# Gated cross-attention: score, K, O, Q in each step, x1 in x2's parts, K laid by ScalarE

**Profile.** The page is one execution under the profiler, slowest core; times in us unless marked ns, Lnnn a source line. Parts: engine busy times, 40 slices in busy tenths (PEclk is TensorE's granted clock), DMA queues, the critical chain, the costliest instruction groups (busy, mean ns, idle before and its releaser), DMA issues.

```text
span 283.8 us, 7842 instructions
## 1 busy us (share of the span) xinstructions
PE 265.7 (94%) x3124; PEld 216.1 (76%) x3124; DVE 244.4 (86%) x370; ACT 133.9 (47%) x271; POOL 113.1 (40%) x118
## 2 busy tenths in 40 slices
PE   6979997999999598999999999999999999598995
PEld 6858786888888486888878887788878877486775
DVE  2689997998672999999999999999999699998883
ACT  5456878736852059220870149320880118136410
POOL 3029513122850287305941278305932039012731
PEclk9999999999999899999999999999999999989999
DMA  6997761612466334354617235264315220140413
GB/s 212 388 323 260 176 202 40 140 49 79 161 209 151 104 122 148 95 126 148 203 49 190 77 130 164 79 142 148 116 46 125 87 74 3 73 79 2 148 38 111
DMA packets 57830, 37.03 MB, mean 130 GB/s; under 512 B 35920, under 2 KB 45392, under 8 KB 57808
## 3 DMA queue, kind: packets, MB, share of 16 engines
q1 hardware_dynamic: 57808, 36.73, 43.3%
HBM read 25.71 MB, written 11.01 MB: 129 GB/s over the span
## 4 chain that ended last, share of the span: by engine, by line
DVE 39%; PE 26%; DMA 14%; issue 13%; SPq 4%; ACT 2%; DVEq 1%; POOL 1%; POOLq 0%; ACTq 0%
PE acc L479 22%; DVE xa_parts L953 5%; DVE stats L972 5%; DMA out<-late 5%; DVE q_pad L1063 4%; DMA v_scratch<-v_or_norm 4%; DVE late L1156 3%; DMA late<-wv_t 2%; DVE spread L1119 2%; DMA raw_spare<-wo_t 2%; DVE x_parts L953 2%; SPq L380 2%; DVE q_t L1048 2%; DVE k_t L1032 2%; DVE v_or_norm L1025 1%
## 5 line engine op out<-in xcount | busy, mean ns | idle before, releaser
L479 PE MATMUL acc<-wf_parts,x_parts 128*128 128x512 f32 (+1 forms) x204 | 47.2, 382 | 2.8 <-DVE x_parts L953 2.0
L1320 POOL TENSOR_TENSOR rstd<-var_eps,minus_half 128x1 f32<-128x1 f32 (+1 forms) x24 | 20.8, 868 | 68.7 <-DVE var_eps L983 68.3
L479 PEld LDWEIGHTS acc<-wf_parts,x_parts 128*128 128x128 f32 x204 | 36.3, 189 | 11.8 <-DVE x_parts L953 3.7
L479 PE MATMUL acc<-wo_parts,xa_parts 128*128 128x512 f32 x168 | 42.6, 407 | 2.6 <-DVE xa_parts L953 1.7
L818 ACT ACTIVATE late<-attn_ps 32x256 f32<-32x256 f32 x108 | 40.6, 376 | 3.2 <-PE attn_ps L636 0.8
L479 PEld LDWEIGHTS acc<-wo_parts,xa_parts 128*128 128x128 f32 x168 | 31.9, 194 | 10.5 <-DVE xa_parts L953 2.5
L479 PE MATMUL acc<-wq_parts,xa_parts 128*128 128x512 f32 x144 | 35.6, 404 | 3.1 <-DVE xa_parts L953 3.1
L479 PEld LDWEIGHTS acc<-wq_parts,xa_parts 128*128 128x128 f32 x144 | 28.1, 196 | 9.6 <-DVE xa_parts L953 3.6
L479 PE MATMUL acc<-wv_parts,ctx_parts 128*128 128x512 f32 x144 | 34.9, 395 | 0.0
L479 PE MATMUL acc<-wk_parts,ctx_parts 128*128 128x512 f32 x144 | 34.0, 391 | 0.0
L1359 POOL TENSOR_TENSOR spread<-probs_t,same_token 128x768 f32<-128x768 f32 x6 | 8.8, 1469 | 56.2 <-DVE probs_t L1102 56.2
(11 more groups left out here) (122 smaller groups left out, 444.8 us busy)
## 6 DMA issues: line engine op xcount, KB each, us to landing
x_norm<-x SPq DMA_DIRECT2D x8, 512.0 KB, 4.9
v_scratch<-v_or_norm SPq DMA_DIRECT2D x8, 512.0 KB, 3.1
v_keys<-v_scratch SPq DMA_DIRECT2D x16, 256.0 KB, 3.7
x_res<-x SPq DMA_DIRECT2D x8, 512.0 KB, 3.5
ctx_raw<-ctx_t SPq DMA_DIRECT2D x7, 512.0 KB, 4.9
out<-late SPq DMA_DIRECT2D x13, 256.0 KB, 2.5
x_scratch<-raw_spare SPq DMA_DIRECT2D x5, 512.0 KB, 3.0
raw_spare<-x_scratch SPq DMA_DIRECT2D x20, 128.0 KB, 2.6
```

Source lines behind the costliest of these rows:

```text
L479: last = pe.matmul(dst, left(a, k), right(b, k), start=(n == 0), stop=(n == len(terms) - 1))
L1320: nc.gpsimd.tensor_tensor(rstd[which][:, t], var_eps[which][:, t], minus_half[:, t], ALU.pow).then_inc(n_rstd[which], count)
```

**Timings so far.**

- median of three runs: 285.47 us
- profiled execution, its own time: 285.54 us
- its span, first to last instruction: 283.8 us
- TensorE (matmul) busy: 265.7 us, 94%
- VectorE busy: 244.4 us, 86%
- ScalarE busy: 133.9 us, 47%
- GpSimd busy: 113.1 us, 40%
- mean granted TensorE clock: 0.988
- starts of the O layer in two steady steps: 151.89 and 184.07 us

**Computes.**

```python
# x, ctx: (4, 512, 512) fp32; H = 16 heads of HD = 32; attention is over the heads of one token
Q = (layernorm(x) @ Wq.T + bq).reshape(4, 512, 16, 32)
K = (ctx @ Wk.T + bk).reshape(4, 512, 16, 32)
V = (ctx @ Wv.T + bv).reshape(4, 512, 16, 32)
score = einsum('bshd,bsgd->bshg', Q, K)          # 16 x 16 for each token
attn = einsum('bshg,bsgd->bshd', softmax(score), V).reshape(4, 512, 512)
x = x + tanh(g_xattn[0]) * (attn @ Wo.T + bo)
x = x + tanh(g_ffn[0]) * (layernorm(x) @ (weight * scale_weight[:, None]).T + bias)
```

**Patch.** In steady steps TensorE does score, K, O, Q instead of score, O, K, Q; x1 of the chunks from 3 on is put in x2's parts. K's bias and layout move from one VectorE operation to 16 activations, VectorE turns K ahead of the spread and of the O residual, and x2's statistics are taken for both tiles together, ahead of the next chunk's first norm. ScalarE normalizes x2 ahead of the next x1 and makes ctx's high part ahead of attn's. GpSimd makes x2's two roots as one operation and does its row additions behind the padded queries. The output store is issued ahead of V's load. K's layer waits for the low part of ctx only when it uses it.

```diff
--- before.py
+++ after.py
@@ -300,7 +300,7 @@
 
         def x1_parts(c):
 
-            return spare_parts if final(c) else xa_parts
+            return xa_parts if isinstance(c, int) and c < FIRST_BOUNCED else x2_parts
 
         def ctx_of(c):
 
@@ -451,9 +451,10 @@
                     load_x_quads(i + 2)
                 if exists(i + 1):
                     save_v(i + 1)
-                    load_v(i + 1)
                 if exists(i - 1) and not late_f(i - 1):
                     save_y(i - 1)
+                if exists(i + 1):
+                    load_v(i + 1)
 
             steps(sp, sync_step, ahead=3)
 
@@ -498,9 +499,9 @@
                         if a == LO and low_ready:
                             low_ready(j)
                         if b == LO:
-                            pe.wait_ge(w_lo, pieces_to(n, j))
                             if within and j == pieces - 1:
                                 within()
+                            pe.wait_ge(w_lo, pieces_to(n, j))
                         for t in range(TILES):
                             for k in ks:
                                 ends = j == pieces - 1 and b == LO and k == ks[-1]
@@ -549,9 +550,12 @@
                            lambda t: pe.wait_ge(x1_lo, TILES * c + t + 1))
 
             def k_layer(c, prev="v", tiles=range(TILES)):
-                if 0 in tiles:
-                    pe.wait_ge(ctx_lo, 2 * (c + 1))
-                rows_layer(ctx_of(c), "wk", k_mm, lambda t: bank_free(prev, c - 1, t), whole("k", c), tiles=tiles)
+                def high_ready(t):
+                    if t == 0:
+                        pe.wait_ge(ctx_hi, 2 * (c + 1))
+                    bank_free(prev, c - 1, t)
+                rows_layer(ctx_of(c), "wk", k_mm, high_ready, whole("k", c),
+                           lambda t: pe.wait_ge(ctx_lo, 2 * (c + 1)), tiles)
 
             def first_k_layer():
                 def ctx_low(j):
@@ -685,8 +689,8 @@
                     v_layer(2, "q", (1,))
                     pe.wait_ge(w_lo, pieces_to(WF, 1))
                     return f_layer(0, "o", 0)
+                k_layer(i + 1)
                 o_layer(i - 1)
-                k_layer(i + 1)
                 q_layer(i + 1)
                 attend(i)
                 if late_f(i - 1):
@@ -725,17 +729,18 @@
             def x1_high(c):
 
                 def free(t):
-                    if final(c):
-                        return
-                    if exists(c - 2) and not first(c - 2):
-                        act.wait_ge(o_mm, TILES * (c - 1))
+                    if by_pe(c):
+                        reached(act, q_mm, 2 * c)
                     else:
-                        reached(act, q_mm, 2 * c)
+                        act.wait_ge(f_mm, TILES * (c - 2))
                 turned_hi(x1_parts(c), x1_turned, x1_hi, c, free, x1_source(c))
 
             def x2_high(c, tiles=range(TILES)):
                 def free(t):
-                    reached(act, f_mm, TILES * (c - 1) + t + 1 if isinstance(c, int) and c > 0 else TILES * c)
+                    if exists(c + 2) and not first(c):
+                        act.wait_ge(q_mm, TILES * (c + 3))
+                    elif not first(c):
+                        act.wait_ge(f_mm, TILES * (c - 1) + t + 1)
                 turned_hi(x2_parts, x2_turned, x2_hi, c, free, x2_source(c), tiles)
 
             def ctx_high(c):
@@ -828,10 +833,10 @@
 
             def attn_high(c, tile):
 
-                if tile == 0 and late_f(c - 1):
+                if tile == 0 and first(c - 1):
+                    act.wait_ge(q_mm, TILES * (c + 2))
+                elif tile == 0 and not first(c):
                     act.wait_ge(o_mm, TILES * c)
-                elif tile == 0 and not first(c):
-                    act.wait_ge(q_mm, TILES * (c + 2) if exists(c + 1) else TILES * CHUNKS)
                 if final(c):
                     act.wait_ge(a_out, MOVES * c - QH + MOVES // 2 * (tile + 1))
                     act.wait_ge(a_out_dve, QH + MOVES // 2 * (tile + 1))
@@ -898,10 +903,10 @@
                 x2_apply(0, 1)
                 x2_high(0)
                 x1_apply(3)
+                ctx_high(3)
                 attn_copy(1, (1, 2, 3))
                 attn_high(1, 0)
                 attn_high(1, 1)
-                ctx_high(3)
 
             def last_softmax_step(i):
 
@@ -927,10 +932,11 @@
                     return x2_high(i - 1)
                 exp(i)
                 x1_high(i + 1)
+                k_bias(i + 1)
+                x2_apply(i - 1, 0)
+                x2_apply(i - 1, 1)
                 if exists(i + 2):
                     x1_apply(i + 2)
-                x2_apply(i - 1, 0)
-                x2_apply(i - 1, 1)
                 if late_f(i - 1):
                     attn_copy(i, (0, 1))
                     x2_high(i - 1)
@@ -938,10 +944,10 @@
                 else:
                     x2_high(i - 1)
                     attn_copy(i)
+                if exists(i + 2):
+                    ctx_high(i + 2)
                 attn_high(i, 0)
                 attn_high(i, 1)
-                if exists(i + 2):
-                    ctx_high(i + 2)
 
             steps(act, scalar_step)
 
@@ -971,14 +977,14 @@
                     dve.wait_ge(o_out, TILES * c + t + 1)
                 nc.vector.bn_stats(stats[which][:, t, :], src[:, t, :]).then_inc(n_stats[which], 1)
 
-            def variance(which, c, tiles):
-
-                done = TILES * c + tiles[-1] + 1
-                dve.wait_ge(n_stats[which], done)
+            def aggregate(which, c, tiles=(0, 1)):
+                dve.wait_ge(n_stats[which], TILES * c + tiles[-1] + 1)
                 dve.sem_inc(dve_passed, 1)
                 for t in tiles:
                     nc.vector.bn_aggr(moments[which][:, t, :], stats[which][:, t, :]).then_inc(n_aggr[which], 1)
-                dve.wait_ge(n_aggr[which], done)
+
+            def variance(which, c, tiles=(0, 1)):
+                dve.wait_ge(n_aggr[which], TILES * c + tiles[-1] + 1)
                 t = slice(tiles[0], tiles[-1] + 1)
                 nc.vector.tensor_scalar(var_eps[which][:, t], moments[which][:, t, 1], EPS, None,
                                         ALU.add).then_inc(n_eps[which], len(tiles))
@@ -986,6 +992,7 @@
             def norm_stats(which, src, c, tiles=(0, 1)):
                 for t in tiles:
                     row_stats(which, src, c, t)
+                aggregate(which, c, tiles)
                 variance(which, c, tiles)
 
             def x1_turn(c):
@@ -1002,8 +1009,8 @@
                                             rstd[which][:, t:t + 1], ALU.subtract, ALU.mult
                                             ).then_inc(n_done[which], 1)
 
-            def second_stats(c, t):
-                norm_stats(1, x2_of(c), c, (t,))
+            def second_stats(c, *tiles):
+                norm_stats(1, x2_of(c), c, tiles)
 
             def second_apply(c, t):
                 if t == 0:
@@ -1178,9 +1185,12 @@
             dve.wait_ge(bv_in, DMA)
             v_bias(0, 0)
             v_bias(0, 1)
-            norm_stats(0, x_norm, 1)
+            for t in range(TILES):
+                row_stats(0, x_norm, 1, t)
+            aggregate(0, 1)
             q_turn(0, 0)
             q_turn(0, 1)
+            variance(0, 1)
             q_bias(0)
             norm_apply(0, x_norm, x_norm, 1)
             w_low(WO, 0)
@@ -1280,18 +1290,16 @@
                 scores_turn(i)
                 softmax_a(i)
                 x1_turn(i + 1)
+                softmax_b(i)
+                k_turn(i + 1, 0)
+                k_turn(i + 1, 1)
+                spread_first(i)
                 o_residual(i - 1, 0)
-                softmax_b(i)
+                x1_low(i + 1)
                 o_residual(i - 1, 1)
-                x1_low(i + 1)
+                second_stats(i - 1, 0, 1)
                 if exists(i + 2):
                     norm_stats(0, x_norm, i + 2)
-                spread_first(i)
-                second_stats(i - 1, 0)
-                second_stats(i - 1, 1)
-                k_turn(i + 1, 0)
-                k_turn(i + 1, 1)
-                k_bias(i + 1)
                 q_turn(i + 1, 0)
                 q_turn(i + 1, 1)
                 q_pads(i + 1)
@@ -1404,25 +1412,39 @@
             scale_w(1)
             ctx_low(2)
 
+            def second_step():
+                spread_last(1)
+                root(1, 0, 0, 1)
+                root(1, 0, 1, 1)
+                root(0, 3)
+                pool.wait_ge(x2_lo, TILES)
+                x2_bias(0)
+                ctx_low(3)
+                res_bias(1)
+
             def pool_step(i):
-                if exists(i) and not shared_spread(i):
-                    spread_last(i)
-                if exists(i + 2) and not first(i - 1):
-                    root(0, i + 2)
-                if exists(i - 1):
+                if first(i):
+                    root(0, 2)
+                    pool.wait_ge(rows_scaled, 2)
```

(26 more changed lines are left out.)

**Outcome.** The edit saved 3.7% of the run time.

The kernel after takes 274.53 us (median of 4 runs, 273.68 to 277.91) against 285.43 us before: 10.9 us less, a ratio of 0.963 with a 95% interval of 0.956 to 0.971. The forecast was 284.0 us, with 280.5 as the lower end of its range. Ratios here leave out an execution over 1.5% above the fastest of its kernel, as 277.91 us is; the medians keep it. On another occasion the same kernel took 275.76 us against 286.22 us (0.963, 0.959 to 0.966).

What follows compares the result with a forecast made beforehand. TensorE was taken to bound the kernel: six steps times 0.38 us (2.3 us at most), plus about 1 us at 216 to 245 us, less about 1.5 us of new waits, gave about 1.5 us gain: 284.0 us, range 280.5 to 288.0.

Steps and rivals of the forecast that it cites:

- what TensorE can win: Where the change acts, TensorE sets the time and loses no product, so only its idle time can be won.
- about 1 us near the end: Stretch at 216 to 245 us: about 1 us of TensorE idle time gained, of up to 1.8 us there.
- 1.5 us of new waits: Loss subtracted from the gain; new costs included both tiles' statistics before the first normalization, estimated 0 to 1 us later.
- the F layer's wait of 0.38 us: TensorE's idle time in 158 to 187 us, waiting for x2's low part; six steps gain 2.3 us at most.
- Laying K on ScalarE: Sixteen activations, 5.5 us a step, fit on ScalarE; K's transposes done some 8 us before x2's statistics; VectorE loses a 2.29 us addition.
- VectorE's pads: With GpSimd's additions behind the padded queries, VectorE's large operations should be shorter; no size given.
- how the time could end higher: VectorE, held by attn's low part, turns scores 1 to 2 us late, holding TensorE 1 us in six steps: 291.5 us.

**Why the prediction was wrong.**

**The main cause of the outcome.** The kernel before lost 10 us because its program on SyncE issued V's load, which waits for V's save to land, ahead of the output store of rows that were ready. VectorE waited 8.2 us in all for stores, 5.00 us in one step and 2.56 us in another, before it could reuse the rows, and everything behind it came late: x1's low part, Q's pads, attn's low part, and through them TensorE. With nothing but the store moved ahead of V's load the kernel took 275.72 us, and the whole change took 275.76 us on the same occasion (286.22 us before). That was not the only remedy in the change: VectorE's new order, with the residual that needs the store behind the softmax, also takes the wait away. The whole change with the store put back behind V's load took 274.73 us, with no wait of VectorE for it. So either the store's place or the rest of the change is enough, and the two don't add. VectorE's residual moved later by itself is not enough: 278.89 us.

The Trainium skill, DMA: Bandwidth & Descriptors, "Anatomy of one DMA — SWDGE (gpsimd) path", says that a transfer's wait for a semaphore is held on the engine that issues it, before dispatch. That section is on transfers that GpSimd issues; here SyncE does. By that rule everything behind such a transfer in the issuing program waits too; the trace agrees: a store whose rows were ready at 81.9 us was issued at 87.17 us, behind a load that waited from 80.5 to 84.7 us.

**The step that failed: what TensorE can win.** The prediction took TensorE's idle time in one steady step, 0.38 us, times six, and about 1 us near the end, less 1.5 us of new waits (1.8 us, which it called about 1.5); 10.9 us were measured. It read the wrong stretch. The step from 80.49 to 118.05 us was 37.56 us long and not 32.2, with 3.13 us of waiting in Q, 0.84 us in F, and a clock that fell behind the wait. With the store alone moved it became 32.42 us: 5.14 us in one step. The end held 3.9 us more (27.42 to 26.07 us and 41.75 to 39.16 us). The store was left out of the sum altogether, although the list of waits had a line for it, 8.2 us in four waits, the longest 5.0 us.

**Idle time was priced without the clock.** Twenty matmuls of Q took 6.39 us behind the 3.13 us wait, at a granted clock of 0.73; in a steady step 20 take 4.83 us. So the wait cost 3.13 us and 1.56 us more. Near the end, eight matmuls of O behind a wait of 1.73 us, with waits of 0.76 and 0.85 us shortly ahead of it, took 3.68 us at a clock of 0.54; with the store alone moved they wait 0.93 us and take 2.11 us, so another 1.57 us. Not every wait has this price: with only VectorE's residual moved later the same eight wait 1.40 us and take 2.14 us.

**The steady waits: a collision, not a margin of the old order.** The prediction took the F layer's wait of 0.38 us as what the new order could win in each step, and gave it no cause. It was 0.84, 0.44, 0.38 and 0.32 us in four steps in a row. In the last three of them VectorE's subtraction for attn's first low part (128x512) took 2.53 to 2.67 us, GpSimd's subtraction for ctx's low part having started 0.28 to 0.41 us before it. With the store alone moved there is one such step, with a wait of 0.7 us and a subtraction of 2.28 us; in the three steps after it VectorE starts 0.07 us before GpSimd, the subtraction takes 0.69 us, F doesn't wait, and the steps are 31.70 us instead of 32.2. With only VectorE's residual moved later, GpSimd stays 0.37 to 0.42 us ahead, the subtraction takes 2.52 to 2.59 us, and F waits 0.37 to 0.43 us in steps of 32.2 us. So wait and collision go together in all three kernels; that the one keeps up the other is a reading, which no run tested by itself. The kernel after has the collision too (2.58 us), but there VectorE has idle time to take it.

**New waits, 1.5 us: not found.** The prediction feared that one norm for both tiles would delay x2's turn. x2 was normalized from 97.41 us, with the attention product ending at 99.6 us. GpSimd's root for both tiles took 0.70 us. What appeared instead was small and elsewhere: Q waits for its PSUM bank, 0.76 us once and 0.1 to 0.2 us in the steady steps, since O's residual stands behind VectorE's part of the spread.

**Right, but of little weight.** Laying K on ScalarE did fit. It is worth about 2 us inside the new order (without it the kernel took 277.66 us, and 195.0 instead of 193.0 us from its third score), and it isn't needed without that order: the store alone, with K laid by VectorE, takes 192.8 us from there. VectorE's pads did get shorter, from a mean of 2105 ns to 1282 ns. In the new order holding GpSimd's row additions behind these pads adds nothing that shows: without it the kernel took 275.51 us. In the kernel before with the store moved, the same hold took the time from the third score from 192.8 to 190.4 us. The forecast of how the time could end higher, VectorE turning the scores 1 to 2 us late in each step, did not come about. With TensorE's order alone put back VectorE did hold TensorE, but by another path: 295.67 us, with Q waiting 2.9 us a step for a bank behind K's transposes.

**Open.** The collision of VectorE and GpSimd was never changed alone, and why VectorE gets out of it with the store moved and not with its residual moved later is not known. In the kernel after with the first O residual ahead of the spread, 2.5 us were won behind the third score where the waits for Q's bank had been 1.3 us; what the rest consists of was not looked into. Whether K laid by ScalarE would add to the kernel before with the store moved was not run.

**What to carry to other kernels.**

Read the whole table of step lengths before choosing a steady step: one step that is 5 us too long is worth more than all the steady idle time. Where a short wait comes back in each step, look also at how long the operations ahead of it take: here one took 2.5 or 0.7 us by which of two engines started 0.1 to 0.4 us sooner. In a program that issues transfers in order, put a transfer that is ready ahead of one that must wait for another to land, above all where an engine needs the first to free a buffer. When two changes remove the same wait, undo each alone and do each alone: here moving one line gave all, and moving that same line back lost nothing.

**What the runs showed that was not expected.**

- Some short waits of TensorE cost it half as much again or more: 3.13 us idle were followed by 1.56 us lost to a granted clock of 0.73, 1.73 us by 1.57 us at 0.54. Others cost nothing more: the eight matmuls behind a wait of 1.40 us in another run took 2.14 us.
- An order on one engine that fits another's badly costs more than any part of this change brings: TensorE's two layers swapped back, with VectorE's order left as it was, made 295.67 us from about 275 us. In the profiled execution (300.28 us) 14.7 us are waits for a PSUM bank, and the 24 matmuls behind one of them take 7.3 to 8.6 us instead of 5.70.
- The kernel before with three edits of a few lines (the store ahead, Wo's second half later in the start-up, GpSimd's row additions behind the padded queries) took 272.52 us. There VectorE is busy 83% of the steady steps instead of 95% (78.05 of 94.20 us, 91.81 of 96.60 us before), TensorE had no idle time and the step was 31.44 us; with VectorE at 92% (87.11 of 95.10 us, the store alone) TensorE had none either, and it was 31.70 us. The 0.26 us don't show as idle time of TensorE; they lie in the F layer, whose 24 matmuls take 5.84 us with the store alone and 5.60 us with the three edits.
- The kernel after with two edits (VectorE's first O residual ahead of the spread, Wo's second half later in the start-up) took 271.45 us, the shortest.
- VectorE's subtraction of 128x512 took 0.69 us when it started 0.07 us ahead of a GpSimd subtraction of 128x1024, and 2.5 to 2.7 us when it started 0.3 to 0.4 us behind it; GpSimd's took 2.93 and 2.40 us.
